# Writing out all twenty pipeline steps of a GCN + attention kernel instead of looping over ten of them

## The edit

The loop and its body go; the same Python function writes the instructions of steps 4 to 13 as it did those of the other ten. Values that were sums of a register are now constants. No instruction that computes or transfers is added or taken away, and their order on each engine stays.

```diff
@@ -168,12 +168,7 @@
         def run(eng, step):
 
 
-            for i in range(-2, 4):
-                step(i)
-            with eng.Fori(0, (B - 6) // 2) as r:
-                step((r, 4))
-                step((r, 5))
-            for i in range(B - 2, B + 2):
+            for i in range(-2, B + 2):
                 step(i)
```

## What the kernel has to compute

```python
# _L0: graph convolution
deg_inv_sqrt = where(adj.sum(1) > 0, rsqrt(adj.sum(1)), 0)
norm_adj = adj * deg_inv_sqrt[:, None] * deg_inv_sqrt[None, :]
gcn = einsum('nm,bmo->bno', norm_adj, einsum('bni,io->bno', x, weight)) + bias
x = layernorm(x + gcn)
# _L1: attention with 8 heads of 32, masked where adj == 0
q, k, v = split_heads(x @ w_qkv)
attn = softmax(where(adj == 0, -inf, q @ k.T * 32 ** -0.5))
o = (attn @ v) @ w_proj + b_proj
x = layernorm(x + o + (layernorm(o) * ln_gamma + ln_beta))
```

## Where the time went without the edit

| | before |
|---|---|
| time, median of 3 runs | 982.56 us (981.89 to 983.21) |
| the profiled execution: time, span | 981.39 us, 979.4 us |
| busy over the span | PE 883.4, VectorE 787.1, ScalarE 752.8, GpSimd 96.9 us |
| chain that ended last | PE 52%, VectorE 7%, ScalarE 5%, issue 5% |
| steps 2 to 3, 210 to 264 us | PE busy 52.81 of 54.00 us, granted clock 1.00 |
| steps 4 to 5, 319 to 373 us | PE busy 52.74 of 54.00 us, granted clock 1.00 |
| 504 to 510 us | PE busy 5.61 of 6.00 us, granted clock 1.00 |
| 510 to 516 us | PE busy 4.30 of 6.00 us, granted clock 0.72 |
| 516 to 522 us | PE busy 5.58 of 6.00 us, granted clock 1.00 |
| DMA queues of kind "instruction" | 89 packets, 0.88 MB |

### Its profile

One profiled execution on the slowest core, in us unless ns is written; L12 is line 12 of the kernel. 1 busy time (PEld: TensorE's weight loads), 2 busy tenths in 40 slices (PEclk: granted clock), 3 DMA queues, 4 the chain that ended last, 5 costly groups with the idle time before them and its releaser, 6 DMA issues.

```text
span 979.4 us, 17561 instructions
## 1 busy us (share of the span) xinstructions
PE 883.4 (90%) x4672; PEld 546.2 (56%) x4672; DVE 787.1 (80%) x2393; ACT 752.8 (77%) x1869; POOL 96.9 (10%) x82
## 2 busy tenths in 40 slices
PE   2576899999999999899999999899998999999882
PEld 2465656556565656566555665556565566645431
DVE  7438785889888888789877898888878898887867
ACT  2115898888888888788878888788868888899971
POOL 6102020110110111010110111011011111000100
PEclk9976999999999999999999999999999999999997
DMA  4073927255554536256562626455461645555001
GB/s 129 28 102 60 124 42 89 46 80 84 77 97 71 87 60 88 58 65 98 76 98 46 89 53 91 72 76 97 70 83 43 88 77 66 87 66 88 1 23 43
DMA packets 48857, 71.42 MB, mean 73 GB/s; under 512 B 4992, under 2 KB 23424, under 8 KB 48768
## 3 DMA queue, kind: packets, MB, share of 16 engines
q1 hardware_dynamic: 48768, 70.54, 47.1%
HBM read 11.27 MB, written 8.39 MB: 20 GB/s over the span
## 4 chain that ended last, share of the span: by engine, by line
PE 52%; DVE 7%; issue 5%; ACT 5%; DVEq 0%; DMA 0%; ACTq 0%; SPq 0%
PE ps L293 15%; PE ps L457 8%; PE ps L441 7%; PE ps L421 7%; PE ps L444 7%; PE ps L324 6%; ACT neg_s L554 2%; DVE neg_s L737 2%; ACT pt L546 1%; DVE y L780 1%; DVE stats L744 1%; DVE yt_lo L684 1%; ACT yt_hi L515 1%; DVE res L801 0%; PE ps L429 0%
## 5 line engine op out<-in xcount | busy, mean ns | idle before, releaser
L554 ACT ACTIVATE neg_s<-neg_s,neg_max 128x512 f32<-128x512 f32 x512 | 368.7, 723 | 69.3 <-DVE neg_max L737 49.5
L737 DVE CUSTOM_DVE_ANT_0 neg_s<-ps,negmask 128x512 f32<-128x512 f32 x512 | 332.7, 686 | 76.7 <-issue 38.4
L546 ACT ACTIVATE pt<-ps 128x512 f32<-128x512 f32 x512 | 274.7, 591 | 22.4 <-PE ps L444 22.4
L444 PE MATMUL ps<-q_stack,k_stack 98*128 98x512 f32 x512 | 269.5, 583 | 2.4 <-DMA q_stack<-c_rows 2.3
L441 PE MATMUL ps<-negmask_t,ident_b 128*128 128x512 bf16 x512 | 199.4, 389 | 15.2 <-ACT pt L546 15.2
L421 PE MATMUL ps<-k_stack,q_stack 96*128 96x512 f32 x512 | 172.4, 411 | 9.2 <-DVE neg_max L737 6.9
L457 PE MATMUL ps<-pt,v 128*32 128x512 f32 x1024 | 139.7, 619 | 0.0
L421 PEld LDWEIGHTS ps<-k_stack,q_stack 96*128 96x128 f32 x512 | 98.0, 192 | 42.9 <-DVE neg_max L737 17.4
L441 PEld LDWEIGHTS ps<-negmask_t,ident_b 128*128 128x128 bf16 x512 | 49.4, 96 | 128.7 <-issue 83.2
L444 PEld LDWEIGHTS ps<-q_stack,k_stack 98*128 98x128 f32 x512 | 102.6, 200 | 3.6 <-DMA q_stack<-c_rows 3.0
L554 ACT ACTIVATION_READ_ACCUMULATOR neg_s<-neg_s,neg_max 128x1 f32 x512 | 100.5, 196 | 0.0
(11 more groups left out here) (94 smaller groups left out, 1371.1 us busy)
## 6 DMA issues: line engine op xcount, KB each, us to landing
q_stack<-stage_hi SPq DMA_DIRECT2D x64, 256.0 KB, 6.9
k_stack<-stage_hi SPq DMA_DIRECT2D x64, 256.0 KB, 8.1
x_raw<-in_x SPq DMA_DIRECT2D x32, 256.0 KB, 3.2
q_stack<-stage_lo SPq DMA_DIRECT2D x32, 256.0 KB, 5.6
k_stack<-stage_lo SPq DMA_DIRECT2D x32, 256.0 KB, 9.8
out<-res SPq DMA_DIRECT2D x16, 512.0 KB, 3.2
pt<-in_adj SPq DMA_DIRECT2D x1, 1024.0 KB, 5.1
q_stack<-c_rows SPq DMA_DIRECT2D x64, 8.0 KB, 1.8
```

Of the source, the lines that this page charges most:

```text
L444: nc.tensor.matmul(ps[:, bank, :], k_stack[parity(b)][0:KC, h, m * P:(m + 1) * P], q_stack[parity(b)][0:KC, h, :], start=False, stop=True) ...
L546: nc.scalar.activation(pt[:, u % PT_RING, n, :], ps[:, st_bank(u, n)[0], :], ACT.Exp).then_inc(p_exp, 1)
L554: nc.scalar.activation(neg_s[:, k % MS_RING, :], neg_s[:, k % MS_RING, :], ACT.Exp, bias=neg_max[:, parity(b), col], scale=-1.0, accum_out ...
L737: nc.vector.tensor_tensor_reduce(out=neg_s[:, k % MS_RING, :], in0=ps[:, SA + (k if k < 4 else k + 1 if k < 20 else k + 2) % 2, :], in1=ne ...
```

## Timing with the edit

The kernel now needs 1.8% less time.

| | before | after |
|---|---|---|
| time, median of 6 runs | 983.13 us (981.89 to 984.48) | 965.18 us (964.87 to 966.81) |
| ratio, 95% interval | | 0.9821 (0.9808 to 0.9833) |
| the profiled execution: time, span | 981.39, 979.4 us | 966.81, 965.0 us |
| executed instructions in the trace | 17,561 | 15,492 |
| step 5 to 6 (before: across a turn's end): PE busy, granted clock | 54.96 of 58.12 us, 0.97 | 53.19 of 54.40 us, 1.00 |

The kernel is faster by 16.4 to 18.9 us. The work is the same; TensorE executes 4,672 matmuls in both.

A forecast was written before the change was run, and what follows sets the result against it. The prediction took TensorE to bound the steady steps, with turns' ends and loop entry on its path. Removing 4 x 3.7 + 0.9 = 15.7 us from 982.56 gave 966.9, forecast as 967 us, range 963 to 972 us.

The forecast's parts named there:

- The length of a turn's end: Step 5 to 6, across a turn's end: 58.12 us, 3.7 us more than inside a turn, the same at all four.
- The loop's entry: Entering the loop: 55.29 less 54.42, or 0.9 us, on TensorE's path and removed by the change.
- The split of the 3.7 us: At a turn's end: ScalarE stands 4.64 us, TensorE then 2.09 us; the clock's fall to 0.72 makes up the rest.
- register arithmetic and waits on registers are free: Steps inside the loop: 54.41 us against 54.42 written out, so these cost nothing that TensorE doesn't hide.
- a straight program is fetched in time: Ten more steps fetched in a straight line: counted as nothing, since steps 2 and 3 ran so at 54.42 us.
- The feared stall in every step: Rival: straight programs fetch too slowly, 10 x 3.7 us more in the ten steps, 1004 us; slower by over 0.2%: 0.03.
- the sum: Forecast gain over the kernel: four turns' ends and the entry, 4 x 3.7 + 0.9 = 15.7 us.

## Review

### Why the prediction was right

**The cause is instruction fetch at the loop's turns, above all ScalarE's.** At each of the loop's four turns' ends ScalarE stood 4.6 us, and two instruction packets came in meanwhile; TensorE ran out of exponentials, stood about 2.1 us, and then, where it was read, ran for some 3.4 us at a granted clock of 0.50. With the loop kept and its closing branch announced ahead by a hint in each turn, the kernel took 966.86 us against 965.18 for the written-out program and 983 for the plain loop. So some 16.4 of the 18 us go with the announcement, and by the reading above are that fetch. Sixteen taken branches around an empty instruction, put into the written-out program, left it at 966.03 us: a branch as such is not what cost. From what length of body on a turn's end costs this is not shown by any run. The prediction itself named no cause; it read from the trace that ScalarE stood with nothing to wait for but its own next instruction, and counted what this cost.

**The length of a turn's end was read rightly from steps inside the profile.** The prediction compared a step across a turn's end (58.12 us) with steps inside the body and written out (54.41 and 54.42 us), and took 3.7 us for each of four. After the change the same step took 54.40 us, and steps 5 to 13 together became 14.83 us shorter. The loop's entry, sized at 0.9 us, was worth about 0.6 in this trace: from step 3 to step 5 it is 109.14 us after and 109.70 before. It is a cost of another kind than a turn's end. In the kernel before VectorE waited 0.9 us there for the transfer of x and TensorE then 1.2 us for VectorE. With the closing branch announced that step still took 55.64 us; with ScalarE alone left in its loop it took 54.43.

**The split of the 3.7 us was right, and it has equal halves.** TensorE's idle time in that step fell by 1.95 us. Its busy time for the same 292 matmuls fell by 1.77 us, since the granted clock over the step was 0.97 before and 1.00 after. TensorE had been idle 2.1 us before the clock fell, at the second turn's end from 1.00 to 0.50 for about 3.4 us.

**That register arithmetic and waits on registers are free was right.** The looped kernel with the announced branch executed 17,586 instructions, the written-out one 15,492, and their steps away from the loop's entry and ends were both 54.4 us.

**That a straight program is fetched in time was right in the steady steps.** Eight steps in a row took 54.4 us each (435.33 us in all). The feared stall in every step (1004 us) did not come.

**The turns of the engines overlap, they don't add.** With ScalarE alone written out the kernel took 972.39 us and the four long steps were on average 1.6 us above 54.40; VectorE then stood 2.3 us at its own turn's end, and ScalarE and TensorE waited for it. With ScalarE alone looped it took 978.89 us and the four steps were on average 3.2 us above. The sum, 4.8 us, is more than the 3.7 us of all five looped, so the stalls hide one another in part. That the 1.6 us are VectorE's alone is not shown, since GpSimd, SyncE and TensorE were looped with it.

**What stays open.** The medians fell by 17.95 us, between 16.4 and 18.9, and the sum was 15.7 us. The profiled spans fell by only 14.4 us: 0.35 before step 3, 0.56 from there to step 5, 14.83 in steps 5 to 13, and 1.3 us given back behind them. The profiled execution after was the slowest of its six (966.81 us) and that of before faster than all others (981.39 us), so the spans understate the gain. The excess after lies in one place. From step 14 to step 15 this trace takes 47.07 us, where the kernel before takes 45.57 and the written-out kernel with the small loops 45.54, and in it VectorE stands 2.61 us on "issue" before one maximum, against 1.09 and 1.11 us in those two. The timeline of VectorE after:

```profile
880.27 0.69 DVE L732 CUSTOM_DVE_ANT_0 neg_s<-ps,negmask 128x512 f32<-128x512 f32 x1 [2.61 <-issue]
```

In the same step the granted clock after was 0.50 from 875 to 878 us, and TensorE was busy for 43.30 us over 223 matmuls; in those two it was busy for 41.80 us over as many, at 1.00.

Without these 1.5 us the spans would differ by 15.9 us, which is what the sum gives. Whether the long stand is a late fetch in straight code or goes with the lower clock was not settled, nor why the untraced executions of the kernel before took a median of 983.13 us, 1.7 us more than the traced one; that is where the rest of the gain lies.

### What to carry to other kernels

Measure a loop's turn as the difference of two step lengths in one trace, one across the turn's end and one inside the body, and multiply by the turns: here 4 x 3.7 us, 14.8 of the 18, told most of the gain before anything was built. Look at the engine that has "issue" before its first instruction of the body, and at whether TensorE's next operand hangs on it; the turns of several engines overlap, so freeing one leaves the next (here VectorE's 2.30 us once ScalarE's 4.64 were gone). Where an engine stands at its turn's end as here, announcing the closing branch can give nearly what writing it out gives (966.86 against 965.18 us here) with the program kept short.

### What the runs showed of the hardware that was not expected

- A loop whose branch was announced fetched fewer instruction packets than the plain loop, 66 against 89, and than the written-out program, 82.
- With only ScalarE looped, its stall of 4.7 us at the second turn's end left TensorE idle for 2.18 us and brought back the lower clock: 0.97 over that step. At the first turn's end of the same execution the stall was 3.79 us and TensorE's gap 1.33 us, and the clock stayed at 1.00. So it did with ScalarE alone written out, where TensorE's gap was 0.41 us.
- With one looped engine among four written out the kernel fetched more than with all five written out: 95 instruction packets against 82.
